# At the change of token halves, the next step's activation and gate product are put ahead of the low-rank copy and addition

### Which function is being tuned?

```python
def _qlora_linear(x, wq, A, B):
    w = jnp.tile(wq, (1, 4))
    base = x @ w.T
    lora = x @ A.T @ B.T
    return base + lora * 0.5
gate = jax.nn.silu(_qlora_linear(x, w1q, a1, b1))     # 1376 columns
up = _qlora_linear(x, w3q, a3, b3)
return _qlora_linear(gate * up, w2q, a2, b2)
# after attention-like layers:
x = x + _L0_ffn_ref(_layernorm(x, axis=-1), ...)
```

### Which lines change?

On ScalarE the copy of the low-rank sum, and the cast of the third tile's sum that followed it, move from after step 12 to after the activation (and scaling) of step 13. On VectorE the addition moves from after the weighing of step 11 to after the gate product of step 13, ahead of the weighing of step 12. Nothing is added or left out.

```diff
@@ ScalarE @@
                 if not alone(i):
                     weigh(i)
-                if i == UPS:
+                if i == UPS + 1:
                     take_lora(0)
...
                 if i == UPS + 5:
                     split_gs(1, 0)
-                elif i % 4 == 0 and i and i != UPS + 4:
+                elif i == UPS + 1:
+                    split_gs(0, FT - 1)
+                elif i % 4 == 0 and i and i != UPS and i != UPS + 4:
                     split_gs((i // 4 - 1) // FT, (i // 4 - 1) % FT)
@@ VectorE @@
             for i in range(2 * UPS):
                 gate_up(i)
+                if i == UPS + 1:
+                    sum_lora(0)
                 if i:
                     weigh(i - 1)
-                if i == UPS:
-                    sum_lora(0)
```

### Where does the old version spend its time?

The page is one execution under the profiler, slowest core; times in us unless marked ns, Lnnn a source line. Parts: engine busy times, 40 slices in busy tenths (PEclk is TensorE's granted clock), DMA queues, the critical chain, the costliest instruction groups (busy, mean ns, idle before and its releaser), DMA issues. The chain is left out here.

```text
span 721.7 us, 11824 instructions
## 1 busy us (share of the span) xinstructions
PE 701.8 (97%) x3634; PEld 583.6 (81%) x3634; DVE 491.2 (68%) x1294; ACT 308.9 (43%) x917; POOL 353.5 (49%) x300
## 2 busy tenths in 40 slices
PE   8689999999999999999999999999999999999997
PEld 7577888888888888888888888888888887766675
DVE  6977766666666566667666666676666567679956
ACT  5642334343544342434343434343444335975431
POOL 1698534353546243536452425464434243577633
PEclk9999999999999999999999999999999999999999
DMA  8523111111111010101110111021101007000011
GB/s 302 177 87 89 45 31 30 31 44 30 45 45 44 30 29 30 44 29 44 44 53 21 29 30 44 29 52 47 48 16 30 1 1 199 1 1 1 0 59 58
DMA packets 19774, 35.50 MB, mean 49 GB/s; under 512 B 2651, under 2 KB 3931, under 8 KB 19731
## 3 DMA queue, kind: packets, MB, share of 16 engines
q1 hardware_dynamic: 19731, 35.01, 16.2%
HBM read 32.91 MB, written 2.10 MB: 49 GB/s over the span
## 5 line engine op out<-in xcount | busy, mean ns | idle before, releaser
L1258 POOL TENSOR_TENSOR pr<-pr,rc 128x512 f32<-128x512 f32 x64 | 66.6, 1041 | 293.9 <-DVE rc L1082 293.9
L764 ACT CAST pT_h<-ps 128x512 fp32r<-128x512 f32 x64 | 37.5, 585 | 240.9 <-PE ps L532 240.9
L1034 DVE TENSOR_TENSOR pT_l<-ps,pT_h 128x512 fp32r<-128x512 f32 x64 | 44.2, 691 | 104.7 <-ACT pT_h L764 104.6
L258 PE MATMUL ps<-wo_h,o_h 128*128 128x512 f32 x256 | 106.5, 416 | 1.2 <-DVE o_l L1046 1.0
L1229 POOL TENSOR_TENSOR qr<-qr,rot 128x512 f32<-128x512 f32 x80 | 102.6, 1290 | 9.9 <-DVE rot L988 9.9
L258 PE MATMUL ps<-xT_h,wq_h 128*128 128x512 f32 x256 | 104.1, 407 | 0.8 <-DVE rot L988 0.7
L804 ACT ACTIVATE pr<-pr,nmx 128x128 f32<-128x128 f32 x256 | 99.8, 393 | 11.8 <-DVE nmx L1063 11.8
L260 PE MATMUL ps<-xT_h,wq_l 128*128 128x512 f32 x256 | 100.4, 392 | 0.0
L260 PE MATMUL ps<-wo_h,o_l 128*128 128x512 f32 x256 | 100.2, 391 | 0.0
L259 PE MATMUL ps<-wo_l,o_h 128*128 128x512 f32 x256 | 100.2, 391 | 0.0
L259 PE MATMUL ps<-xT_l,wq_h 128*128 128x512 f32 x256 | 99.7, 389 | 0.0
(11 more groups left out here) (156 smaller groups left out, 1514.1 us busy)
## 6 DMA issues: line engine op xcount, KB each, us to landing
stg<-in_stream SPq DMA_DIRECT2D x96, 256.0 KB, 2.7
xres<-in_x SPq DMA_DIRECT2D x8, 256.0 KB, 7.2
out<-ost SPq DMA_DIRECT2D x7, 256.0 KB, 2.0
spm<-in_spmask SPq DMA_DIRECT2D x1, 1024.0 KB, 8.2
g_raw<-in_w1q SPq DMA_DIRECT2D x1, 688.0 KB, 4.6
g_raw<-in_w3q SPq DMA_DIRECT2D x1, 688.0 KB, 7.8
bg_raw<-in_bg_rows SPq DMA_DIRECT2D x1, 516.0 KB, 8.7
bu_raw<-in_bu_rows SPq DMA_DIRECT2D x1, 516.0 KB, 11.2
```

The costliest lines, as they stand in the source:

```text
L258: pe.matmul(dst, a_hi, b_hi, start=first, stop=False)
L1034: dve.tensor_tensor(pT_l[:], ps[:, 4, :], f(pT_h[:]), ALU.subtract).then_inc(pT_lod, 1)
L1258: pool.tensor_tensor(pr[:, n % 2], pr[:, n % 2], rc[:, n % 2, :].rearrange("p (h a) -> p h a", a=1) .to_broadcast([P, HG, P]), ALU.mult).t ...
```

### What were the times without the change?

| | before |
|---|---|
| median of 3 runs | 723.5 us (722.92 to 723.52) |
| the profiled execution's own time | 723.44 us |
| its span in the profile | 721.7 us |
| TensorE matmul busy | 701.8 us (97%) |
| VectorE busy | 491.2 us (68%) |
| ScalarE busy | 308.9 us (43%) |
| GpSimd busy | 353.5 us (49%) |
| VectorE busy from 671 to 684 us | 12.22 of 13.00 us |

### What did the forecast say?

TensorE was taken as the bound around the change of halves: 0.8 us gained at step 15, waited again at step 16 with 0.3 to 0.5 more, summed as +0.4 on 723.5, giving 723.8 us, range 723.0 to 724.4.

### What happened to the run time?

New time over old: 1.0029, so close to no change.

| | before | after |
|---|---|---|
| median (7 runs each) | 723.52 us (722.92 to 724.4) | 725.91 us (725.01 to 726.53) |
| ratio | | 1.0029, 95% interval [1.0019, 1.0039] |
| profiled execution | 723.44 us, span 721.7 | 725.01 us, span 722.9 |
| its mean granted TensorE clock | 0.999 | 0.994 |

The change costs 2.4 us, between 1.4 and 2.8 by the interval. Every one of the seven executions after has a mean clock of 0.994 or 0.995.

A forecast was written before the change was run, and what follows sets the result against it.

The forecast's parts named there:

- the wait of 0.71 us at step 15: TensorE's wait for product 13 at 677.55; predicted to vanish, with product 13 ready at 676.49 instead of 677.50.
- the weighing would then wait for the copy, and product 14 come 0.3 to 0.5 us later: New half's first weighing behind copy and scaling: 677.87 instead of 677.41, product 14 0.46 us later, 0.3 with overlap.
- gains 0.8 us at step 15 and waits it all again: TensorE starts step 15 0.8 us sooner, but at step 16 waits that again and 0.3 to 0.5 us more.
- 723.5 and 0.4: The forecast's sum: +0.4 us for the change on the 723.5 us of before, put at 723.8 us.
- The way to slower that I named: Late weighing also delays GpSimd's sum and product 15; step 17 waits, 1.6 us lost, 725.1 us; slower by over 0.2%: 0.05.

### Why was the prediction wrong?

I had forecast 723.8 us, no measurable change; it became 725.91, 2.4 us slower.

- **That the wait of 0.71 us at step 15 would go.** Right: product 13 no longer stood behind the copy and the addition, and step 15 started with no wait.
- **That the weighing would then wait for the copy, and product 14 come 0.3 to 0.5 us later.** Right, and the size too: the weighing waited 0.74 us for the copy, and step 16 started 0.49 us later counted from step 12 (9.53 us against 9.04). With the copy alone put ahead of the scaling, it started at 8.73.
- **That TensorE "gains 0.8 us at step 15 and waits it all again", so that only the sum of the waits counts.** This step failed: it took the clock as unchanged, with no reason given. Two waits of 0.71 and 0.37 us with a step's matmuls between them became one standstill of 1.8 us. In two of three profiles the granted clock then fell from 1.0 to 0.5, from 2.4 to 1.2 GHz, for 3.4 us. From step 16 to step 17 it was 4.91 us in a profile with this fall and 3.27 in one without: 1.64 us, three times the wait that I had priced.
- **How often it fell.** The place of a fall shows only in a profile. Three profiles have the long standstill at step 16: two of the changed kernel and one of it with five idle matmuls put ahead of the attention loop. The fall at step 16 is in the second and the third. For the other executions only the mean clock is known. It was 0.995 or lower in 14 of 19 executions of the changed kernel, and in 9 of 76 of the kernel before; on the chip where both ran side by side, in 7 of 12 and in 5 of 29.
- **Main cause.** The one longer standstill at step 16, which costs 0.49 us by itself and 1.64 us more where the clock falls behind it. When the copy was put ahead of the scaling, which shortened the standstill to 0.96 us, the time was 723.45 us, where the changed kernel beside it took 725.35 and the kernel before 724.02, and 8 of the 12 executions of the changed kernel were slower than every one of this one. That is 1.9 us back for a step 16 that starts 0.8 us sooner; the spread of the executions is too wide to say by the times alone that the wait is not enough. When three idle matmuls were put into the standstill, which left the start of step 16 where it was, the time was 724.44 us, and in its profile no fall followed at step 16. The 0.9 us that this gave back is within the spread of the executions, but with either edit the mean clock was 0.995 or lower in only 2 of 12. So undoing the standstill takes the loss away, and that is shown; that the clock has the larger share of it rests on the traces and on these clocks more than on the times.
- **The sum.** 723.5, with 0.5 of wait and 1.6 for a fall at step 16, makes 725.6, inside the interval of the measured change (724.9 to 726.3). This is an estimate, and for the seven timed executions it is argued and not shown. Only one of them has a profile, and it lost its time otherwise. Its single fall, at 21 us in the first stage, lasted 6.8 us and was followed by a loss of 0.75 us; there was none at step 16. The mean clock does not tell the two cases apart: it is 0.994 in this one and was 0.995 in a profile with two falls of 3.4 us, and the other six have 0.994 or 0.995. So they can have had either. Low clocks slow the kernel before as well: its nine executions at 0.995 or lower have a median of 724.96 us. How much of the 2.4 us came from the first stage in those six stays open.
- **What else I had wrong.** 723.5 and 0.4 make 723.9, not 723.8, and TensorE waits a third time near the change of halves, 0.29 us at step 12; it does so in both kernels, so neither matters. The way to slower that I named, a further wait at step 17 that brings the time to 725.1, did not come: step 17 followed the matmuls before it with no wait. That the measured time lies nearer to 725.1 than to my forecast is luck.

The Trainium skill, "TensorE: Matmul & The Clock Gate", section "What's actually happening", gives the clock two levels, 1.2 and 2.4 GHz, set by how busy the engine has lately been, and says that the switch comes at another point from run to run of the same kernel. The traces agree: the clock stands at 1.0 or at 0.5, and what lies between is a mean over a stretch with both. The changed kernel kept 1.0 behind the standstill of 1.81 us at step 16 in one profiled execution, and fell to 0.5 for 3.4 us behind that of 1.80 us in another. The kernel before did both as well: in the first stage it kept 1.0 in one profiled execution, after 3.05 us of standing still, and fell to 0.5 in another, after 3.57 us.

### What carries over to other kernels?

Where TensorE is what everything waits for, do not add up its waits only: look at the longest single one. Two short waits with matmuls between them cost their sum here; joined into one of 1.8 us they brought, in two of three profiles, a stretch at half the clock that cost 1.6 us more. And when an instruction is moved behind another on an in-order engine, look at whom its result releases: here a copy of 0.6 us, moved behind a scaling that waits for another engine, held up VectorE by 0.74 us, and putting it one place ahead let VectorE go on without a gap.

### What did the runs show that I had not expected?

- The same fall of 3.4 us costs more in one place than in another: 1.64 us at step 16, and nothing that the traces show in the first stage. From the end of the standstill there to step 12 it took 648.52 to 648.83 us in four profiles with such a fall, and 648.81 us in one of the kernel before without. Only the fall of 6.8 us was followed by a loss, of 0.75 us.
- The clock fell at step 16 after a standstill of 1.8 us, not during it: the matmuls slowed down 0.6 and 1.0 us after they had started again. The length of the wait alone does not decide it. Standstills of 1.81 us at step 16, and of 1.76, 2.37 and 3.05 us in the first stage, were followed by no fall in their traces, and one of 2.43 us in the first stage had a fall.
- Five idle matmuls put ahead of the attention loop, into time in which TensorE stood still, made the kernel before slower, 724.57 us against 723.56, and its spread larger, up to 728.7 us. Two of three profiles of kernels with them had a standstill of 1.8 to 2.0 us inside the loop near 380 us. The pages of these two count 26 packets of instruction loads on one queue, where the third and the kernel before have 17. That the loads cause the standstill was not tested.
